# Output rows, two norms and the quantised network as one stage over quads of 512 tokens

**Profile.** How to read it: one execution, slowest core, us unless ns; L and a number is a source line. 1 busy time by engine, 2 the same in 40 slices (tenths; PEclk the granted TensorE clock), 3 DMA queues, 4 the chain that set the end, 5 groups by cost and what they waited for, 6 DMA issues and landing times. The chain is left out here.

```text
span 1344.4 us, 21240 instructions; the slowest of 8 cores (1329.8 to 1344.4 us)
## 1 busy us (share of the span) xinstructions
PE 1114.6 (83%) x7584; PEld 797.8 (59%) x7584; DVE 820.2 (61%) x1825; ACT 650.8 (48%) x1062; POOL 246.4 (18%) x279
## 2 busy tenths in 40 slices
PE   2926989999999999984699993589999999984886
PEld 2823434344444444434588873478888888874775
DVE  4335687778788787816555557455555555543786
ACT  3401465566666666674522236234435444344444
POOL 2010010101011110102100003242221321201664
PEclk9955698799999999997699996789999999996999
DMA  3891003033030312003110100210111101004840
GB/s 94 201 121 24 1 2 49 9 41 45 6 48 2 49 22 29 2 1 86 24 25 16 25 0 1 55 32 1 32 32 33 32 1 32 17 1 145 228 148 9
DMA packets 38419, 57.93 MB, mean 43 GB/s; under 512 B 9963, under 2 KB 30253, under 8 KB 35885
## 3 DMA queue, kind: packets, MB, share of 16 engines
q1 hardware_dynamic: 38317, 56.57, 19.9%
HBM read 47.57 MB, written 8.72 MB: 42 GB/s over the span
## 5 line engine op out<-in xcount | busy, mean ns | idle before, releaser
L1277 DVE TENSOR_REDUCE n_pieces<-n_M 128x1 f32<-128x512 f32 (+3 forms) x640 | 348.0, 602 | 66.1 <-PE n_M L1166 59.0
L1166 PE MATMUL n_M<-keys,queries 48*128 48x512 f32 (+2 forms) x640 | 246.3, 465 | 59.3 <-DVE n_pieces L1277 26.8
L1191 PE MATMUL n_S<-queries,keys 50*128 50x512 f32 (+2 forms) x640 | 235.2, 452 | 13.7 <-DMA queries<-n_rows 11.5
L1166 PEld LDWEIGHTS n_M<-keys,queries 48*128 48x128 f32 x640 | 117.4, 200 | 202.8 <-DVE n_pieces L1277 142.8
L1247 ACT ACTIVATE N<-n_S 128x1024 f32<-128x1024 f32 (+3 forms) x160 | 141.2, 898 | 76.3 <-PE n_S L1191 74.3
L1247 ACT ACTIVATE X<-n_S 128x1024 f32<-128x1024 f32 (+3 forms) x160 | 140.4, 900 | 77.9 <-PE n_S L1191 76.0
L1191 PEld LDWEIGHTS n_S<-queries,keys 50*128 50x128 f32 x640 | 108.2, 193 | 26.5 <-DMA queries<-n_rows 12.3
L1561 PE MATMUL w_O<-w_rowsH,w_ptH 128*128 128x256 f32 x320 | 96.2, 301 | 3.6 <-DVE w_ptL L1744 2.8
L1637 ACT CAST w_ptH<-w_TR 128x512 fp32r<-128x512 f32 x80 | 46.8, 585 | 103.9 <-PE w_TR L1544 103.9
L1561 PE MATMUL w_O<-w_rowsH,w_ptL 128*128 128x256 f32 x320 | 90.2, 282 | 0.0
L1491 PE MATMUL w_S<-xH,w_reach 128*128 128x512 f32 x256 | 89.0, 399 | 1.4 <-DVE w_reach L1696 1.4
(11 more groups left out here) (283 smaller groups left out, 2578.1 us busy)
## 6 DMA issues: line engine op xcount, KB each, us to landing
split_qk<-f_stage SPq DMA_DIRECT2D x32, 256.0 KB, 5.9
e_wS<-in_expert_weights SPq DMA_DIRECT2D x4, 1920.0 KB, 23.8
keys<-split_qk SPq DMA_DIRECT2D x48, 128.0 KB, 6.7
queries<-split_qk SPq DMA_DIRECT2D x48, 128.0 KB, 7.7
X<-in_L_attn_x SPq DMA_DIRECT2D x8, 512.0 KB, 8.0
e_wS<-in_expert_weights SPq DMA_DIRECT2D x2, 1536.0 KB, 13.8
e_gate<-gates SPq DMA_DIRECT2D x4, 704.0 KB, 21.6
queries<-n_rows SPq DMA_DIRECT2D x128, 2.0 KB
```

The lines of the kernel that those rows point to most:

```text
L1166: m = pe.matmul(out[:, 0:max(width, 2 * P)], ops.side(queries, h)[:, p % 2, i * P:(i + 1) * P], ops.side(keys, h)[:, p % 2, c * TQ:c * TQ ...
L1191: m = pe.matmul(S[:, n % 2, h, at:TQ], ops.side(keys, h, 2)[:, p % 2, j * P:(j + 1) * P], ops.side(queries, h, 2)[:, p % 2, qi * TQ + at:( ...
L1277: dve.tensor_reduce(pieces[:, k % 2, h, i % BQ, c:c + 1], src[:, 0:width], AX.X, ALU.max)\
```

**Starting point.**

- time, median of 3 runs: 1349.79 us (1343.41 to 1401.29)
- the profiled execution's own time: 1346.11 us
- its span on the slowest core, which the rows show: 1344.4 us
- PE, DVE, ACT, POOL busy: 83%, 61%, 48%, 18% of the span
- granted TensorE clock, mean of the eight cores: 0.915 to 0.928

**Task.**

```python
x = x + _layernorm(_L0_attn_ref(_layernorm(x), w_project, w_out))      # 16 heads of 16, causal
x = x + _layernorm(_L0_ffn_ref(_layernorm(x), gate_w, gate_scale, up_w, up_scale, down_w, down_scale))
x = x + _layernorm(_L1_attn_ref(_layernorm(x), ...))                   # 16 heads of 128, causal
x = x + _layernorm(_L1_ffn_ref(_layernorm(x), ...))                    # 64 experts, top 8

def _L0_ffn_ref(h, gate_w, gate_scale, up_w, up_scale, down_w, down_scale):   # int32 weights, inner width 1024
    dequant = lambda wq, scale: (wq.astype(float32) - 128.0) * scale[:, None]
    g, u = h @ dequant(gate_w, gate_scale).T, h @ dequant(up_w, up_scale).T
    return (silu(g) * u) @ dequant(down_w, down_scale).T
```

**Modification.**

`output_rows`, `gated_ffn` and `own_rows` become one block, `middle`. `MiddleSteps` lists its steps in one order, which every engine follows for its own part: VT, XT and ZT turn a quad's attention rows, its normed rows for the network, and its normed rows for layer 1; RW is the output rows; ST and AP are the two halves of one of a quad's four norms (r = 0 and 2 follow a layer and are added to `X`, r = 1 and 3 precede one); G is gate and up of one of eight inner blocks, M the split of their product, D its part of the down product; YE takes a quad's result out; C picks own rows. The rows of quad q + 1 and the last norms of quad q - 1 stand between the G and D of quad q. A norm's square root is a power on GpSimd. The network's weights come from the host turned, in 12 parts of 128 x 512; GpSimd subtracts the zero point and splits them in three instructions for each part between its own in `narrow_attention`, with `mask_own` as the staging buffer, and they stay in SBUF. Their scales are applied to the products. The down product is summed over all eight blocks in PSUM. The three masks of `constants` move into `middle`; small tiles of `Norm` and of the attention move into tiles that lie idle then.

```diff
-            dve.wait_ge(c_row, 16)
-            dve.wait_ge(c_key, 1)
-            for s in range(3):
-                dve.tensor_scalar(sh.mask_own[:, s, :], key, row[:, s:s + 1], MASKED, ALU.is_gt, ALU.mult)
...
-def output_rows(nc, sh, ops, V):
...
-def gated_ffn(nc, tag, sh, iters, nch, load, n_in, n_out, quantised, norm, last=None, end=None):
...
-def own_rows(nc, sh, own_blocks):
...
+                    if step in ffn.loads:
+                        n = ffn.loads[step]
+                        if n:
+                            sp.wait_ge(s_raw, 16 * n)
+                        if n >= ffn.SLOTS:
+                            sp.wait_ge(s_prep, 3 * (n - ffn.SLOTS + 1))
+                        ffn.load(sp, n).then_inc(s_raw, 16)
...
+                    if step in ffn.turns:
+                        n = ffn.turns[step]
+                        if n % 3:
+                            pool.wait_ge(s_prep, n)
+                        else:
+                            pool.wait_ge(s_raw, 16 * (n // 3 + 1))
+                        ffn.prepare(pool, n // 3, n % 3).then_inc(s_prep, 1)
...
+NCH = 8
+ZERO_POINT = 128.0
+class FfnWeights:
+    PART = TQ
+    SLOTS = 3
+    def __init__(self, nc, ctx, staging, gate_up, down):
+        sb = lambda n, s: ctx.enter_context(nc.sbuf_tensor("m_" + n, s, F32R))
+        self.guH, self.guL = (sb(n, [P, C, 2, NCH * P]) for n in ("guH", "guL"))
+        self.dH, self.dL = (sb(n, [P, NCH, D]) for n in ("dH", "dL"))
+        self.staging = staging
...
+        self.wide = C * 2 * NCH * P // self.PART
+        parts = self.wide + NCH * D // self.PART
+        turns = [("PV", NQ * p + qi, jj) for p in range(1, PAIRS - 1) for qi in (2, 3) for jj in range(qi - 2, qi + 1)]
+        self.turns = {step: n for n, step in enumerate(turns)}
+        loads = [("PV", NQ - 1, jj) for jj in range(2)] + turns[1::3][:parts - 2]
+        self.loads = {step: n for n, step in enumerate(loads)}
...
+    def prepare(self, pool, n, turn):
+        which, cols = self.part(n)
+        raw = self.staging[:, n % self.SLOTS, :]
+        high, low = self.flat[which + "H"][:, cols], self.flat[which + "L"][:, cols]
+        if turn == 0:
+            return pool.tensor_scalar(raw, raw.bitcast(I32), -ZERO_POINT, 1.0, ALU.add, ALU.mult)
+        if turn == 1:
+            return pool.tensor_copy(high, raw)
+        return pool.tensor_tensor(low, raw, high, ALU.subtract)
+class MiddleSteps:
+    def __init__(self):
+        halves = (range(0, 2), range(2, 4))
+        whole = (range(0, 4),)
+        norm = lambda kind, q, r, parts: [(kind, q, r, b.start, b.stop) for b in parts]
+        turn = lambda kind, q: [(kind, q, c) for c in range(C)]
+        rows = lambda q: [("RW", q, n) for n in range(2)]
+        steps = turn("VT", 0) + rows(0)
+        steps += norm("ST", 0, 0, halves) + norm("AP", 0, 0, halves) + turn("VT", 1)
+        steps += norm("ST", 0, 1, halves) + norm("AP", 0, 1, halves) + turn("XT", 0)
+        for q in range(NQ):
+            aside = [[] for _ in range(NCH)]
+            if q + 1 < NQ:
+                aside[0] += rows(q + 1)
+                aside[1] += norm("ST", q + 1, 0, whole)
+                aside[2] += norm("AP", q + 1, 0, whole)
+                aside[3] += norm("ST", q + 1, 1, whole)
+                aside[4] += norm("AP", q + 1, 1, whole)
+                aside[5] += turn("XT", q + 1)
+            if q + 2 < NQ:
+                aside[7] += turn("VT", q + 2)
+            if q:
+                aside[4] += norm("ST", q - 1, 2, whole)
+                aside[5] += norm("AP", q - 1, 2, whole)
+                aside[6] += norm("ST", q - 1, 3, whole)
+                aside[7] += norm("AP", q - 1, 3, whole)
+            if q >= 2:
+                aside[2] += turn("ZT", q - 2)
+            for ch in range(NCH):
+                n = q * NCH + ch
+                if q and ch == 2:
+                    steps += [("YE", q - 1, h) for h in range(2)]
+                steps.append(("G", n))
+                if n:
+                    steps.append(("M", n - 1))
+                steps += aside[ch]
+                if n >= 2:
+                    steps.append(("D", n - 2))
+        last, q = NQ * NCH - 1, NQ - 1
+        steps += [("M", last), ("D", last - 1), ("D", last)] + turn("ZT", q - 1)
+        steps += [("C", b) for b in range(q * BQ)]
+        for h in range(2):
+            steps += [("YE", q, h), ("ST", q, 2, 2 * h, 2 * h + 2)]
+        steps += norm("AP", q, 2, halves) + norm("ST", q, 3, halves) + norm("AP", q, 3, halves) + turn("ZT", q)
+        steps += [("C", b) for b in range(q * BQ, NB)]
...
+def middle(nc, sh, x_in, ops, V, ffn, scales, down_scale, own_blocks, own_row):
+    plan = MiddleSteps()
+    AHEAD, MIDS = 2, 3
+    with ExitStack() as ctx:
+        sb = lambda n, s, d=F32: ctx.enter_context(nc.sbuf_tensor("m_" + n, s, d))
+        sem = lambda n: ctx.enter_context(nc.semaphore("m_" + n))
...
+            @block.gpsimd
+            def _(pool):
...
+                for step in plan.steps:
+                    if step[0] == "ST":
+                        _, q, r, a, b = step
+                        mine = slice(q * BQ + a, q * BQ + b)
+                        n = plan.at["ST", step]
+                        pool.wait_ge(s_var, n + 1)
+                        pool.tensor_scalar(wide[:, mine], mv[:, r, mine, 1], EPS, 1.0, ALU.add, ALU.mult)\
+                            .then_inc(s_root, 1)
+                        pool.tensor_scalar(minus[:, mine], mv[:, r, mine, 0], -1.0, 0.0, ALU.mult, ALU.add)\
+                            .then_inc(s_root, 1)
+                        pool.wait_ge(s_root, 3 * n + 2)
+                        pool.tensor_tensor(rstd[:, r, mine], wide[:, mine], power[:, 0:b - a], ALU.pow)\
+                            .then_inc(s_root, 1)
+                        pool.wait_ge(s_root, 3 * n + 3)
+                        pool.tensor_tensor(off[:, r, mine], minus[:, mine], rstd[:, r, mine], ALU.mult)\
+                            .then_inc(s_scaled, 1)
+                    if ("add", step) in plan.at:
+                        _, q, r, a, b = step
+                        if r == 0:
+                            pool.wait_ge(x_load[q], 16)
+                        pool.wait_ge(s_app, plan.at["AP", step] + 1)
+                        mine = slice(q * BQ + a, q * BQ + b)
+                        pool.tensor_tensor(sh.X[:, mine, :], sh.X[:, mine, :], sh.N[:, mine, :], ALU.add)\
+                            .then_inc(s_added, 1)
+            @block.tensor
+            def _(pe):
...
+                for step in plan.steps:
+                    kind = step[0]
+                    if kind in ("VT", "XT", "ZT"):
+                        _, q, c = step
+                        if kind != "VT":
+                            applied(pe, q, 1 if kind == "XT" else 3, BQ)
+                        out, src = slot(step), V if kind == "VT" else sh.N
+                        for b in range(BQ):
+                            t = pe.transpose(out[:, b * P:(b + 1) * P], src[:, q * BQ + b, c * P:(c + 1) * P],
+                                             sh.ident[:])
+                        t.then_inc(s_tr, 1)
+                    elif kind == "RW":
+                        _, q, n = step
+                        pe.wait_ge(s_low, plan.at["turn", ("VT", q, C - 1)] + 1)
+                        out = slot(step).rearrange("p (b d) -> p b d", b=2)
+                        for b in range(2):
...
+                        m.then_inc(s_tr, 1)
+                    elif kind == "G":
+                        n = step[1]
+                        q, ch = divmod(n, NCH)
+                        if ch == 0:
+                            pe.wait_ge(s_low, plan.at["turn", ("XT", q, C - 1)] + 1)
+                        inner = slice(ch * P, (ch + 1) * P)
+                        if n >= AHEAD:
+                            pe.wait_ge(s_mid, n - AHEAD + 1)
+                        for i in range(2):
+                            passes = [x for c in range(C) for x in split_passes(
+                                ffn.guH[:, c, i, inner], ffn.guL[:, c, i, inner], sh.xH[:, c, cols(q)],
+                                sh.xL[:, c, cols(q)])]
+                            for k, (w, y) in enumerate(passes):
+                                m = pe.matmul(AB[:, n % 2, i, :], w, y, start=(k == 0), stop=(k == len(passes) - 1))
+                            m.then_inc(s_ab, 1)
+                    elif kind == "D":
+                        n = step[1]
+                        q, ch = divmod(n, NCH)
+                        pe.wait_ge(s_ml, n + 1)
+                        if ch == 0 and q:
+                            pe.wait_ge(s_y, 2 * q)
+                        for b in range(BQ):
+                            qs = slice(b * P, (b + 1) * P)
+                            passes = split_passes(mH[:, n % MIDS, qs], mL[:, n % MIDS, qs], ffn.dH[:, ch, :],
+                                                  ffn.dL[:, ch, :])
```

(257 more changed lines are left out.)

602 lines of the change are left out of this document (128 added, 474 removed).

**Effect.** Faster: a run takes 3.6% less time than it did.

| | before | after |
|---|---|---|
| time, median of 4 runs each | 1346.60 us | 1295.55 us |
| span of the profiled execution, slowest core | 1344.4 us | 1294.9 us |

The ratio is 0.9636, 95% interval 0.9582 to 0.9690: 49 us faster by it, with 42 to 56 inside the interval, and 51 us by the two medians. Some executions of every kernel run in a slower state (1401.29 us, one of the four of before): the medians contain them, the ratios leave them out.

What follows compares the result with a forecast made beforehand. TensorE waits for four quads' norms at two ends (55 and 45 us) and is the limit for 147 us between. 60 us go, the stretch between grows 15: 45 saved, 1305 us, range 1282 to 1328.

Steps and rivals of the forecast that it cites:

- 45 us saved: Over front, stretch between and tail: 248 us to about 203, giving 1305 us in all.
- the price of a turn: On TensorE: eight turns taken as 1.94 us, used for the turns of weights and of norms.
- The front, 55 us to 20: Attention's last value to network's first columns: only one quad's turns, rows and two norms by halves remain, 20 us.
- The tail, 45 us to 20: Network's last result to own rows: only the last quad's two norms, its turn and the last picks remain, 20 us.
- The stretch between, 15 us longer: Between the ends, TensorE the limit for 147 us: loses 12 us of weight turns, gains 22 us and 5 of stalls.
- the 48 turns of weights: In the stretch between: these turns go, at 1.94 us for eight, 12 us.
- 22 and 5 of stalls: Added between: three quads' rows with turns and two turns of norms, 22 us; engines waiting in the common order, 5.
- The turns of the norms: In the stretch between: two turns for each of three quads, 1.9 us each, part of the 22 us.
- The weights under the attention, free: GpSimd's 36 instructions under the attention, about 45 us in 520, fit its idle time and cost nothing.
- The way it could have failed: Common order: 2.5 us standstill for each of 16 norms, 5 us lost in the attention: 1350 us; slower 0.03.

**Why the prediction was right, and which sizes were off.**

The main cause is the order of the steps. The kernel went from 1346.6 to 1295.6 us, and with the one block, the resident weights and all arithmetic kept, and only the four quads' chains of rows and norms put back ahead of the first product and behind the last, it took 1347.4 us, 1.0004 (0.9967 to 1.0042) of the kernel before. In the three stretches that change this takes back 42 of the 48 us, and 6 of the 42 come of ends longer than those of the kernel before. Before, TensorE stood idle for half of two stretches of 58 and 45 us (medians over the cores), in which the norms of all four quads ran: the front, from the attention's last value to the network's first columns, and the tail, from the network's last result to the core's own rows. After, they are 25 and 16 us long and hold one quad's chain each, and the other quads' chains run in the stretch between, behind products that bind TensorE. The prediction of 1305 us (1282 to 1328) rested on this, and its sum of 45 us saved stands beside 48 in the three stretches and 49 in the kernel (by the ratio; 51 by the medians). That it comes this close is in part luck: what was estimated to remain was 5 us too little in the front, 4 too much in the tail and 1 too much in the stretch between, and in the last the price of a turn was wrong. Its terms, one by one:

**The front, 55 us to 20.** It went from 58.0 to 24.8. The saving (33 for 35) comes out only because the front before was longer on most cores than on the one that was read; what remains is 5 us longer than the estimate. Two things in it were not counted. TensorE's granted clock is 0.62 over it, so mostly the lower of its two levels (1.2 of 2.4 GHz), so that the rows of a quad, 24 matmuls, start 0.21 us apart, where they start 0.12 us apart among the products. And the three masks, which the change moves here from the kernel's start, meet GpSimd's picks. The lines of DVE and of GpSimd of after:

```profile
601.99 4.63 DVE L1095 TENSOR_SCALAR mask_own<-m_mid,m_row 128x512 f32<-128x512 int32 x3 [1.31 <-DMA m_row<-in_own_row]
606.54 0.74 DVE L1110 BATCH_NORM_STATS2 m_st<-Y 128x6 f32<-128x256 f32 x2
```

```profile
602.04 3.90 POOL L925 TENSOR_TENSOR m_pick<-ident,m_chosen 128x2048 f32<-128x2048 f32 x1 [3.36 <-DMA m_row<-in_own_row]
```

The same three instructions took 1.28 us at the kernel's start before. Here they hold the first statistics, whose rows lay in `Y` at 604.28, until 606.54: 2.3 us for the first half of the quad, by these rows. The second half's rows lay in `Y` only at 606.84 and its statistics began at 607.66, so for the half on which the quad's columns wait it is 0.8 us at most; a kernel without that delay was not run.

**The tail, 45 us to 20.** It went from 44.6 to 16.3: the estimate was too long by 4 us. The picks of twelve blocks fill TensorE while the last quad's norms run, and on four of the eight cores its granted clock stays at 1.00, the upper level throughout, where it was 0.73 in the tail before; there the tail takes 15.5 us. On the other four, the same instructions and the same last wait of about 2.75 us for the norms, the clock falls to the lower level behind that wait: three cores took 17.1 us at a mean of 0.90, one took 18.4 at 0.81. The Trainium skill ("TensorE: Matmul & The Clock Gate", "What's actually happening") has the clock throttled by default and released by activity; the traces agree in part, with 0.73 before, where TensorE was busy for 21 of 45 us, and 1.00 on the slowest core after, where it was busy for 11 of 15.5, but the same order of instructions got 0.81 on another core.

**The stretch between, 15 us longer.** It grew by 13.8, but the two terms are made of other things than was said, and that their difference fits is luck. This is the step that was wrong: the price of a turn, 1.94 us for eight. It was read in the front of before behind a wait, where the clock was at its lower level (the products right behind it start 0.43 us apart, later ones 0.23), and as the length of a row, to the end of its last matmul, where matmuls overlap. From the first start to the next matmul's start the last such row takes 1.59 us; earlier in the same front, among rows whose matmuls start 0.12 us apart, eight turns take 0.79:

```profile
608.40 1.03 PE L948 MATMUL g_B<-ident,V 128*128 128x128 f32 x8
609.19 0.36 PE L939 MATMUL g_R<-projectH,xH 128*128 128x256 f32 x1
...
654.65 1.94 PE L289 MATMUL DN_f<-ident,N 128*128 128x128 f32 x8 [2.23 <-DVE xL L203]
656.24 0.78 PE L494 MATMUL AB_f<-xH,guH_f 128*128 128x512 f32 x1
```

Among the products eight turns take 0.79 us too, as the timeline of TensorE after shows:

```profile
689.09 1.03 PE L973 MATMUL m_TR<-ident,N 128*128 128x128 f32 x8
689.88 0.36 PE L1014 MATMUL m_DN<-m_dH,m_mH 128*128 128x256 f32 x1
```

So the 48 turns of weights that go are worth 4.7 us (an estimate, 48 / 8 x 0.79), not 12. The stretch lost 11 all the same (146.8 before, 135.8 with both ends in the old order): another 4.0 us were eight waits of TensorE for DVE's split of the middle product ahead of the down product, which the kernel before had:

```profile
PE DN_f L475 <- DVE mL_f L612: 4.0, 8, 0.5
```

With both ends in the old order TensorE shows no such wait, and in the changed kernel a single one, of 1.7 us; 2 us are not followed further. What was put in costs 24.8 us (160.6 less 135.8), against 22 and 5 of stalls: 18 for the front's work and 7 for the tail's, by the runs with one end each in the old order. The turns of the norms in it were priced too high by the same factor. The difference is filled in part by the time in which TensorE stands idle, 3.9 us where it is 1.4 with both ends in the old order, and by the first picks, another 3.9 us, which lie ahead of the last result because DVE's part of the last turn before them stands ahead of the result in its order; some 3 us are not followed further.

**The weights under the attention, free.** From the first DMA of the attention's row maxima to its last value the median over the cores was 489.5 us before and 488.2 after. GpSimd's 36 instructions took 30 us, not the 45 of the estimate, as the rows of the staging tile show (duration in ns: shortest, median, longest; 28 of the 36):

```profile
L776 POOL TENSOR_SCALAR mask_own<-mask_own x12: 617/618/628, 215.9 to 523.2; 128x512 f32<-128x512 int32 x12
L778 POOL CAST m_guH<-mask_own x8: 609/609/610, 216.6 to 407.8; 128x512 fp32r<-128x512 f32 x8
L779 POOL TENSOR_TENSOR m_guL<-mask_own,m_guH x8: 1272/1277/1283, 230.6 to 408.5; 128x512 fp32r<-128x512 f32 x8
```

**The way it could have failed**, 2.5 us of standstill for each of 16 norms in the common order, did not come: in the 161 us between, TensorE waits four times, 5.2 us with the wait ahead of the first product, the longest 1.8. A norm's steps stand a whole inner block apart, about 4.2 us of products, and its handoffs fit in that. **What was not counted**: with the masks gone from the kernel's start the first load of tokens is issued at 2.06 us instead of 4.20. The attention's last value lies 2.3 us earlier (590.5 for 592.8, medians), but it is not shown that this comes of it: with the same code up to there, the three kernels with an end or both in the old order had it at 587.0 to 591.5.

**What to carry to other kernels.**

Where a stage ends in a chain over all tiles and the next begins with one, look at what TensorE does at the seam: here the 100 us of two seams held 48 of its work. Put the chain of tile q + 1 and the end of tile q - 1 between the products of tile q, in one order for all engines with some products' time between the steps of a chain (closer steps were not tried), and only the first and the last tile's chains are left. Take the price of an instruction from a stretch with the granted clock of the place where it will stand, and from the distance of two starts: both together made the turns here 2.5 times too dear. And look at more than one core: the same tail took 15.5 us on four and up to 18.4 on the others.

**What the runs showed of the hardware.**

- Beside an instruction of GpSimd, one of DVE can take far longer. Three masks took 1.28 us alone and 4.63 beside GpSimd's picks. And this split of DVE, 0.68 us in the median of 32, took 1.82 when GpSimd's sum ran from 641.17 to 643.57 (timelines of DVE and of GpSimd, after):

```profile
642.30 1.82 DVE L1131 TENSOR_TENSOR m_mL<-m_mid,m_mH 128x512 fp32r<-128x512 f32 x1
```

```profile
641.17 2.40 POOL L949 TENSOR_TENSOR X<-X,N 128x1024 f32<-128x1024 f32 x1 [2.26 <-ACT N L1059]
```

  The Trainium skill ("SBUF — State Buffer", "SBUF: two separate sides") says that a DVE instruction with two inputs in SBUF and a GpSimd instruction that reads SBUF take a shared pair of ports for their whole length, and that the later one waits; the split ends 0.55 us after the sum, and the trace agrees.
- A power on GpSimd costs more the more elements a lane has: 0.70 us for 128 x 2 and 1.02 for 128 x 4 (1.45 and 1.47 in two rows of twelve), where a product of either size takes 0.20 in most rows.
- Cores run the same attention at different speeds: with the tail in the old order its last value came at 582.7 us on one core and 612.8 on another, with a mean granted clock of 0.95 and 0.88 over the attention. The slowest core's time carries this, so the stretches are compared by medians over the cores.
